# Modulated linear layers with per-token attention: another order of steps in the pipeline's first chunks, and more dummy matmuls in front of the first block

**Trace summary.** One profiled execution on the slowest core, in us unless ns is written; L12 is line 12 of the kernel. 1 busy time (PEld: TensorE's weight loads), 2 busy tenths in 40 slices (PEclk: granted clock), 3 DMA queues, 4 the chain that ended last, 5 costly groups with the idle time before them and its releaser, 6 DMA issues.

```text
span 722.6 us, 21636 instructions
## 1 busy us (share of the span) xinstructions
PE 688.8 (95%) x8886; PEld 671.1 (93%) x8886; DVE 582.7 (81%) x1048; ACT 547.6 (76%) x1072; POOL 115.6 (16%) x107
## 2 busy tenths in 40 slices
PE   7999978999999999999999999999999999989795
PEld 6999978998999999999999999999999999989685
DVE  3669877888889988888988888889988888987672
ACT  4798775777888777778887777888877778875763
POOL 2011122101111110111111101111110111111100
PEclk8999999999999999999999999999999999999999
DMA  9248676767677776777788777678777767766673
GB/s 293 88 151 193 184 207 177 203 148 203 190 215 213 205 185 202 200 205 205 205 213 207 192 209 201 188 215 217 206 187 204 203 192 204 212 176 169 183 205 116
DMA packets 229666, 140.37 MB, mean 194 GB/s; under 512 B 141248, under 2 KB 223168, under 8 KB 229568
## 3 DMA queue, kind: packets, MB, share of 16 engines
q1 hardware_dynamic: 229568, 139.00, 71.1%
HBM read 71.85 MB, written 67.11 MB: 192 GB/s over the span
## 4 chain that ended last, share of the span: by engine, by line
PE 72%; DVE 12%; ACT 8%; DMA 4%; issue 3%; SPq 1%; DVEq 0%; ACTq 0%
PE lin_ps L414 58%; PE y_ps L478 7%; PE s_ps L460 6%; DVE p_bd L805 2%; DVE x_lo L686 1%; DMA yr<-y_turned 1%; ACT p_bd L590 1%; ACT y_hi L511 1%; ACT x_hi L511 1%; DVE v L754 1%; ACT kx L502 1%; DVE y_lo L686 1%; DMA y_turned<-y 1%; DVE sc L792 1%; DMA x<-xT 1%
## 5 line engine op out<-in xcount | busy, mean ns | idle before, releaser
L414 PE MATMUL lin_ps<-x_hi,w_hi 128*128 128x256 f32 x1008 | 287.3, 285 | 6.9 <-DVE w_lo L715 3.5
L414 PE MATMUL lin_ps<-x_hi,w_lo 128*128 128x256 f32 x1008 | 282.0, 280 | 1.5 <-issue 1.5
L414 PE MATMUL lin_ps<-x_lo,w_hi 128*128 128x256 f32 x1008 | 282.2, 280 | 0.0
L414 PEld LDWEIGHTS lin_ps<-x_hi,w_hi 128*128 128x128 f32 x1008 | 190.3, 189 | 17.2 <-issue 13.7
L384 POOL COPY k_bd<-k_rhs 32x1024 f32<-32x1024 f32 x96 | 111.3, 1160 | 565.0 <-DVE k_rhs L743 561.2
L414 PEld LDWEIGHTS lin_ps<-x_lo,w_hi 128*128 128x128 f32 x1008 | 190.4, 189 | 0.0
L414 PEld LDWEIGHTS lin_ps<-x_hi,w_lo 128*128 128x128 f32 x1008 | 190.3, 189 | 0.0
L511 ACT ACTIVATE x_hi<-x,style 128x256 fp32r<-128x256 f32 x252 | 113.3, 503 | 60.0 <-DVE x L764 51.5
L414 PE MATMUL lin_ps<-y_hi,w_hi 128*128 128x256 f32 x528 | 150.3, 285 | 7.5 <-DVE y_lo L686 7.5
L686 DVE SCALAR_TENSOR_TENSOR x_lo<-x,style,x_hi 128x256 fp32r<-128x256 f32 x252 | 146.8, 634 | 12.2 <-ACT x_hi L511 12.1
L414 PE MATMUL lin_ps<-y_hi,w_lo 128*128 128x256 f32 x528 | 149.2, 283 | 0.0
(11 more groups left out here) (61 smaller groups left out, 730.6 us busy)
## 6 DMA issues: line engine op xcount, KB each, us to landing
x<-xT SPq DMA_DIRECT2D x32, 512.0 KB, 5.7
k_turned<-kx SPq DMA_DIRECT2D x32, 512.0 KB, 2.9
k_st<-k_turned SPq DMA_DIRECT2D x128, 128.0 KB, 3.1
v_turned<-k_rhs SPq DMA_DIRECT2D x32, 512.0 KB, 6.0
k_v<-v_turned SPq DMA_DIRECT2D x128, 128.0 KB, 3.6
y_turned<-y SPq DMA_DIRECT2D x128, 128.0 KB, 3.4
yr<-y_turned SPq DMA_DIRECT2D x32, 512.0 KB, 4.6
outT<-o SPq DMA_DIRECT2D x31, 512.0 KB, 4.4
```

Source lines behind the costliest of these rows:

```text
L414: mm = pe.matmul(lin_ps[:, n % NLB, 0:T], w[:, k, m * P:(m + 1) * P], r[:, k, :], start=(q == 0), stop=(q == len(passes) - 1))
```

**Starting point.**

| what | before |
|---|---|
| median of 3 runs | 726.35 us (726.1 to 727.55) |
| the profiled execution's own time | 724.39 us |
| its span | 722.6 us |
| TensorE busy | 688.8 us (95%) |
| VectorE busy | 582.7 us (81%) |
| ScalarE busy | 547.6 us (76%) |
| GpSimd busy | 115.6 us (16%) |
| DMA | 140.37 MB, mean 194 GB/s |

**Reference program.**

```python
styles = w @ (affine_w * gain).T + affine_b          # layer 0
dcoefs = rsqrt(sum((weight * styles[:, None, :])**2, axis=2) + 1e-8)
y = einsum('blc,oc->blo', x * styles[:, None, :], weight) * dcoefs[:, None, :]
x = x + clip(y + bias, -256, 256)

kx = modulated_linear(x, s, k_aff_w, k_aff_b, k_w, k_b).reshape(B, N, 16, 32)
A = softmax(einsum('bnhd,bnjd->bnhj', kx, kx) / sqrt(32), axis=-1)
out = einsum('bnhj,bnjd->bnhd', A, kx).reshape(B, N, 512)
x = x + modulated_linear(out, s, o_aff_w, o_aff_b, o_w, o_b)
```

**Change tried.** The number of dummies behind the styles of L0 goes from 10 to 24. In the fill, TensorE's list has the scores of chunk c+1 in front of the values of chunk c, and the first two O groups stand behind the K group of the same round. The SyncE list, the head of ScalarE's list and the head of VectorE's list are put in another order. `normalise` is cut in two steps, `sums` and `normalise`, which stand behind each other in the loop and in the tail, so that there the order is as it was.

```diff
@@ -57,7 +57,7 @@
     NLB = 4
     GAIN = (float(SD) ** -0.5, 1.0, 1.0)
     SCALE = float(HD) ** -0.5
-    WARM_STYLES, WARM_L0 = 9, 10
+    WARM_STYLES, WARM_L0 = 9, 24
     POOL_GROUPS = 3
     L0, K, O = range(3)
     assert HR == R == CT == 4 and TG == 8 and NG == 32 and TB == 2 * CT * QS
@@ -181,9 +181,10 @@
             + blocks(L0, 0, [2]) + one("styles", K) + blocks(L0, 0, [3]) + blocks(L0, 1) + one("norms", K)
             + blocks(K, 0) + one("styles", O) + blocks(L0, 2) + blocks(K, 1) + one("norms", O) + blocks(L0, 3)
             + one("scores", 0)
-            + blocks(K, 2) + blocks(L0, 4) + one("pv", 0) + one("scores", 1) + blocks(K, 3) + blocks(L0, 5)
-            + one("pv", 1) + one("scores", 2) + blocks(O, 0) + blocks(K, 4) + one("pv", 2) + one("scores", 3)
-            + blocks(O, 1) + blocks(K, 5) + one("pv", 3) + one("scores", 4))
+            + blocks(K, 2) + blocks(L0, 4) + one("scores", 1) + one("pv", 0)
+            + blocks(K, 3) + blocks(L0, 5) + one("scores", 2) + one("pv", 1)
+            + blocks(K, 4) + blocks(O, 0) + one("scores", 3) + one("pv", 2)
+            + blocks(K, 5) + blocks(O, 1) + one("scores", 4) + one("pv", 3))
         pe_program += [step for i in range(FIRST_LOOP, last - 1) for step in pe_steps(i)]
         pe_program += (
             blocks(L0, last - 1) + blocks(O, last - 5, [0, 1]) + blocks(K, last - 1) + blocks(L0, last)
@@ -308,21 +309,21 @@
             v_from_dram(1)
             load_x(6)
             y_to_dram(0)
-            y_from_dram(0)
             v_to_dram(2)
             k_to_dram(3)
+            y_from_dram(0)
             k_from_dram(3)
             v_from_dram(2)
             load_x(7)
             y_to_dram(1)
+            v_to_dram(3)
+            k_to_dram(4)
             y_from_dram(1)
-            v_to_dram(3)
-            store(0, 0, 1)
-            k_to_dram(4)
             k_from_dram(4)
             v_from_dram(3)
             y_to_dram(2)
             y_from_dram(2)
+            store(0, 0, 1)
             v_to_dram(4)
             for i in range(FIRST_LOOP, last - 1):
                 k_to_dram(i - 1)
@@ -632,22 +633,22 @@
                 (O, weights_squared), (3, x_hi_of, 0), (1, k_out, 0), (3, x_hi_of, 1), (1, k_out, 1), (1, k_out, 2),
                 (1, k_out, 3), (O, roots), (2, x1_hi_of, 0), (2, x1_hi_of, 1), (0, copy_keys), (3, l0_out, 0),
                 (3, l0_out, 1), (3, l0_out, 2), (3, l0_out, 3), (4, x_hi_of, 0), (4, x_hi_of, 1), (0, even_scores),
-                (2, k_out, 0), (0, exponentials), (2, k_out, 1), (2, k_out, 2), (2, k_out, 3), (1, copy_keys),
-                (3, x1_hi_of, 0), (3, x1_hi_of, 1), (4, l0_out, 0), (0, spread_some, 0), (0, spread_some, 1),
-                (0, spread_some, 2), (0, spread_some, 3), (4, l0_out, 1), (4, l0_out, 2), (4, l0_out, 3),
-                (5, x_hi_of, 0), (5, x_hi_of, 1), (0, evacuate_y, 0), (0, evacuate_y, 1), (1, even_scores),
-                (3, k_out, 0), (1, exponentials), (3, k_out, 1), (3, k_out, 2), (3, k_out, 3), (2, copy_keys),
-                (4, x1_hi_of, 0), (4, x1_hi_of, 1), (5, l0_out, 0), (1, spread_some, 0), (1, spread_some, 1),
-                (1, spread_some, 2), (1, spread_some, 3), (5, l0_out, 1), (5, l0_out, 2), (5, l0_out, 3),
-                (0, y_hi_of, 0), (0, y_hi_of, 1), (1, evacuate_y, 0), (1, evacuate_y, 1), (2, even_scores),
-                (0, o_out, 0), (2, exponentials), (0, o_out, 1), (0, o_out, 2), (0, o_out, 3), (3, copy_keys),
-                (6, x_hi_of, 0), (6, x_hi_of, 1), (4, k_out, 0), (2, spread_some, 0), (2, spread_some, 1),
-                (2, spread_some, 2), (2, spread_some, 3), (4, k_out, 1), (4, k_out, 2), (4, k_out, 3),
-                (5, x1_hi_of, 0), (5, x1_hi_of, 1), (2, evacuate_y, 0), (2, evacuate_y, 1), (3, even_scores),
-                (1, y_hi_of, 0), (1, y_hi_of, 1), (1, o_out, 0), (3, exponentials), (1, o_out, 1), (1, o_out, 2),
-                (1, o_out, 3), (5, k_out, 0), (4, copy_keys), (3, spread_some, 0), (3, spread_some, 1),
-                (3, spread_some, 2), (3, spread_some, 3), (5, k_out, 1), (5, k_out, 2), (5, k_out, 3),
-                (3, evacuate_y, 0), (3, evacuate_y, 1), (2, y_hi_of, 0), (2, y_hi_of, 1)]
+                (1, copy_keys), (2, k_out, 0), (0, exponentials), (2, k_out, 1), (2, k_out, 2), (2, k_out, 3),
+                (3, x1_hi_of, 0), (3, x1_hi_of, 1), (0, spread_some, 0), (4, l0_out, 0), (0, spread_some, 1),
+                (0, spread_some, 2), (4, l0_out, 1), (0, spread_some, 3), (4, l0_out, 2), (4, l0_out, 3),
+                (5, x_hi_of, 0), (5, x_hi_of, 1), (1, even_scores), (0, evacuate_y, 0), (0, evacuate_y, 1),
+                (3, k_out, 0), (1, exponentials), (2, copy_keys), (3, k_out, 1), (3, k_out, 2), (3, k_out, 3),
+                (1, spread_some, 0), (4, x1_hi_of, 0), (1, spread_some, 1), (5, l0_out, 0), (4, x1_hi_of, 1),
+                (1, spread_some, 2), (5, l0_out, 1), (1, spread_some, 3), (5, l0_out, 2), (5, l0_out, 3),
+                (0, y_hi_of, 0), (0, y_hi_of, 1), (2, even_scores), (6, x_hi_of, 0), (6, x_hi_of, 1),
+                (1, evacuate_y, 0), (1, evacuate_y, 1), (4, k_out, 0), (2, exponentials), (4, k_out, 1),
+                (3, copy_keys), (4, k_out, 2), (2, spread_some, 0), (2, spread_some, 1), (4, k_out, 3),
+                (2, spread_some, 2), (2, spread_some, 3), (5, x1_hi_of, 0), (5, x1_hi_of, 1), (0, o_out, 0),
+                (0, o_out, 1), (0, o_out, 2), (0, o_out, 3), (3, even_scores), (2, evacuate_y, 0), (2, evacuate_y, 1),
+                (3, exponentials), (1, y_hi_of, 0), (1, y_hi_of, 1), (5, k_out, 0), (5, k_out, 1),
+                (3, spread_some, 0), (5, k_out, 2), (3, spread_some, 1), (4, copy_keys), (3, spread_some, 2),
+                (3, spread_some, 3), (5, k_out, 3), (1, o_out, 0), (1, o_out, 1), (1, o_out, 2), (1, o_out, 3),
+                (2, y_hi_of, 0), (2, y_hi_of, 1), (3, evacuate_y, 0), (3, evacuate_y, 1)]
             act_tail = [
                 (last - 3, even_scores), (last - 1, l0_out, 0), (last - 3, exponentials), (last - 1, l0_out, 1),
                 (last - 1, l0_out, 2), (last - 1, x1_hi_of, 0), (last - 1, l0_out, 3), (last - 5, o_out, 0),
@@ -783,11 +784,13 @@
                 dve.tensor_tensor(oh, oh, x1_sb[:, c % NX1, h * half:(h + 1) * half], ALU.add).then_inc(v_out, 1)

             half = KB // 2
-            def normalise(c):
+            def sums(c):
                 dve.wait_ge(a_exp, c + 1)
                 dve.tensor_reduce(out=total[:], in_=sc[:], axis=AX_X, op=ALU.add).then_inc(v_sum, 1)
                 dve.wait_ge(v_sum, c + 1)
                 dve.reciprocal(rcp[:], total[:]).then_inc(v_rcp, 1)
+
+            def normalise(c):
                 dve.wait_ge(v_rcp, c + 1)
                 dve.tensor_tensor(sc[:], sc[:], rcp[:].unsqueeze(2).to_broadcast([P, NG, HEADS]),
                                   ALU.mult).then_inc(v_prob, 1)
@@ -809,43 +812,44 @@
             def dve_steps(i):
                 c0, c1, c2, c3, c4 = range(i, i - 5, -1)
                 return [
-                    (c2, merge_scores), (c2, subtract_maxima), (c0, make_x1, 0), (c2, normalise), (c0, make_x1, 1),
-                    (c0, x1_lo_of, 0), (c0, x1_lo_of, 1), (c2, spread_probabilities), (c1, turn_k), (c2, turn_v),
-                    (i + 1, x_lo_of, 0), (i + 1, x_lo_of, 1), (c4, finish, 0), (c4, finish, 1), (c3, y_lo_of, 0),
-                    (c3, y_lo_of, 1)]
+                    (c2, merge_scores), (c2, subtract_maxima), (c0, make_x1, 0), (c2, sums), (c2, normalise),
+                    (c0, make_x1, 1), (c0, x1_lo_of, 0), (c0, x1_lo_of, 1), (c2, spread_probabilities), (c1, turn_k),
+                    (c2, turn_v), (i + 1, x_lo_of, 0), (i + 1, x_lo_of, 1), (c4, finish, 0), (c4, finish, 1),
+                    (c3, y_lo_of, 0), (c3, y_lo_of, 1)]

             dve_head = [
                 (K, style_of), (0, make_x1, 0), (K, weights_lo, 0), (0, make_x1, 1), (0, x1_lo_of, 0),
                 (K, weights_lo, 1), (0, x1_lo_of, 1), (1, make_x1, 0), (K, demod_of), (1, make_x1, 1),
-                (2, x_lo_of, 0), (2, x_lo_of, 1), (O, style_of), (1, x1_lo_of, 0), (1, x1_lo_of, 1),
-                (O, weights_lo, 0), (2, make_x1, 0), (O, weights_lo, 1), (2, make_x1, 1), (3, x_lo_of, 0),
-                (3, x_lo_of, 1), (0, turn_k), (O, demod_of),
-                (2, x1_lo_of, 0), (2, x1_lo_of, 1), (3, make_x1, 0), (3, make_x1, 1),
-                (4, x_lo_of, 0), (4, x_lo_of, 1), (0, merge_scores), (0, subtract_maxima), (1, turn_k),
-                (0, normalise), (0, turn_v), (3, x1_lo_of, 0), (3, x1_lo_of, 1), (0, spread_probabilities),
-                (4, make_x1, 0), (4, make_x1, 1), (5, x_lo_of, 0), (5, x_lo_of, 1), (2, turn_k), (1, merge_scores),
-                (1, subtract_maxima), (1, normalise), (1, turn_v), (4, x1_lo_of, 0), (4, x1_lo_of, 1),
-                (1, spread_probabilities), (5, make_x1, 0), (5, make_x1, 1), (0, y_lo_of, 0), (0, y_lo_of, 1),
```

(36 more changed lines are left out.)

**Estimate beforehand.** The prediction took TensorE to bound the kernel, busy for 688.8 of 722.6 us. Its sum was 726.35 - 2.7 (start) - 4.0 (middle) = about 719.7 us, range 716.5 to 724.

**Effect.** The kernel now needs 1.4% less time.

| | before | changed |
|---|---|---|
| median | 726.39 us (4 runs, 726.1 to 727.55) | 716.37 us (4 runs, 714.39 to 716.79) |
| ratio | 1 | 0.9863, 95% interval 0.9831 to 0.9896 |
| span of the profiled execution | 722.6 us | 714.9 us |
| TensorE busy | 688.8 us | 693.1 us |

The kernel is 10.0 us faster (1.4%; 7.6 to 12.3 us by the interval), 0.13 us under the lower end of the predicted range. Some executions of a kernel run in a slower state; every ratio and interval here compares the others alone, while the medians of the experiments are of all runs. The page after, its first lines: TensorE is busy for longer in a shorter span, and 28 of its instructions are the new dummies.

The account below looks back on a forecast made before the run.

Parts of the forecast that it names:

- The direction: Sign of the whole kernel's change: faster, chance 0.86, against same 0.08 and slower 0.06.
- the start: TensorE's first blocks: 24 dummies keep the clock, slow 5.98 us become about 3.0; 2.7 us in the sum.
- the middle's term: TensorE's waits for probabilities, values and y_lo, 9.3 us in all: 4 us expected back from the new orders.
- The discount for overlap: Middle: TensorE 3 us earlier finds busy VectorE less ready; some of the 4 us are the start's same microseconds.
- The part after 180 us: Rest of the kernel, after 180 us: keeps its order and its pace.
- The loss that I had feared: A new list puts a step before its data; few us late in four chunks, about 729 us; slower: chance 0.06.

**Why the prediction was right in kind and too small.**

**The direction and the start were right.** I had expected 24 dummies to hold the clock through the first blocks, for 3.0 us, with a delay of 0.85 us absorbed by a wait for weights, and a net 2.7 us. scores(0) starts 2.72 us earlier in the changed kernel. The net is closer than its parts: the slow 5.98 us became 3.55 and not 3.0, and the first block was not delayed, as it starts at 11.04 us against 11.11. Before, TensorE sat idle for 2.65 us and then ran at a granted clock of 0.50 (1.2 GHz) from 13.18 to 19.16 us; afterwards the clock is 1.00 (2.4 GHz) there. The Trainium skill, "TensorE: Matmul & The Clock Gate", section "What's actually happening", says that the throttled state is the default and activity lifts it. The trace agrees: the clock falls only after the idle stretch, and with the stretch filled it does not fall. That held in all eight profiled executions: with 10 dummies the granted clock fell to 0.50 between 11 and 19 us in four of four, with 24 it stayed at 1.00 in four of four. The very first dummies also run slow, 18 in 4.15 us where 48 later ones take 5.62 us, though the profile's row of the granted clock reads 1.00 for both.

**The step that failed is the size of the middle's term.** I expected 4 of the 9.3 us of waits back, since VectorE was busy for 13.84 of 15 us and had the same amount of work. Measured: the stretch from scores(0) to pv(4) went from 89.45 to 82.50 us, so 6.95 us came back, and the listed waits in it fell from 9.24 to 1.84 us. This is the main cause of the measured gain of 10.0 us: with the new orders TensorE hardly waits for the softmax's results and for y any more. With the new orders and the old 10 dummies the stretch took 83.48 us, 6.0 less than before. The amount of VectorE's work was indeed the same (73.75 and 72.09 us busy in the stretch); what I did not count was its order. The clearest of the four chunks is chunk 2. The timeline of VectorE before, in the softmax of chunk 2:

```profile
89.29 0.75 DVE L769 SCALAR_TENSOR_TENSOR sc<-s_ps,odd_mask,sc 128x512 f32<-128x512 f32 x1 [0.35 <-ACT sc L571]
...
92.59 1.10 DVE L743 COPY k_rhs<-k_st 128x1024 f32<-128x1024 f32 x1 [1.10 <-DMA k_st<-k_turned]
...
96.17 0.68 DVE L783 TENSOR_TENSOR o<-o,x 128x512 f32<-128x512 f32 x1
97.00 2.21 DVE L686 SCALAR_TENSOR_TENSOR x_lo<-x,style,x_hi 128x256 fp32r<-128x256 f32 x4 [0.16 <-ACT x_hi L511]
99.13 0.68 DVE L783 TENSOR_TENSOR o<-o,x 128x512 f32<-128x512 f32 x1
99.73 1.66 DVE L805 TENSOR_SCALAR p_bd<-p_turned,tok_mask 128x512 f32<-128x512 f32 x4
101.32 1.29 DVE L754 STREAM_TRANSPOSE v<-k_v 128x512 f32<-128x512 f32 x2
```

The same chain in the changed kernel:

```profile
85.99 0.74 DVE L770 SCALAR_TENSOR_TENSOR sc<-s_ps,odd_mask,sc 128x512 f32<-128x512 f32 x1
...
91.04 0.71 DVE L801 STREAM_TRANSPOSE p_turned<-sc 128x512 f32<-128x512 f32 x1
91.67 1.26 DVE L755 STREAM_TRANSPOSE v<-k_v 128x512 f32<-128x512 f32 x2
92.86 1.64 DVE L808 TENSOR_SCALAR p_bd<-p_turned,tok_mask 128x512 f32<-128x512 f32 x4
```

From the merged scores to both operands of pv(2) it takes 102.61 - 89.29 = 13.3 us before and 94.50 - 85.99 = 8.5 us after. The additions of O(0) and the low parts of x, 3.6 us that no softmax needs, stood inside the chain, with a wait of 1.10 us for a transfer. In the changed kernel they stand behind it, and VectorE's part of p_bd is ready 3.3 us before TensorE starts pv(2), at 97.77 us.

In the other chunks the chain shortened less: 10.2 to 8.8 us for chunk 0, 10.5 to 10.1 for chunk 1, 12.9 to 12.2 for chunk 3. There the scores in front of the values count as well, as they start the chain earlier against its pv. With the values put first again in the changed kernel pv(0) and pv(1) waited 1.43 and 1.55 us, and pv(2) and pv(3) not at all. No run changed VectorE's order alone, so its share is read from the timelines and not shown by a run.

Chunk 3 has one more cost, the masks of p_bd, while GpSimd copies keys; the rows are of the kernel before:

```profile
116.99 3.80 POOL L384 COPY k_bd<-k_rhs 32x1024 f32<-32x1024 f32 x3 [19.24 <-DVE k_rhs L743]
117.44 4.02 DVE L805 TENSOR_SCALAR p_bd<-p_turned,tok_mask 128x512 f32<-128x512 f32 x4
```

The four masks take 4.02 us there and 1.66 us in chunk 2, where GpSimd had ended. In the changed kernel the two overlap for 2.5 us, against 3.4, and the masks take 3.19 us.

**TensorE's list by itself brings half of the gain in waits.** I had given it the gain: 1.75 us of scores in each wait, and K(4) in front of O(0) to cover the 2.7 us for y. That wait stood in front of O(1), as the timeline of the kernel before shows, right behind scores(3), which end at 106.57 us; so it is K(5) in front of O(1) that can cover it:

```profile
109.23 0.36 PE L414 MATMUL lin_ps<-y_hi,w_hi 128*128 128x256 f32 x1 [2.66 <-DVE y_lo L686]
```

With only the scores moved, the waits for pv fell from 6.6 to 0.5 us, but the others grew from 2.7 to 6.1 us; the sum fell by 2.6 us, and the stretch was shorter by 0.6 us. With K before O added, the waits for y were gone and others came, 2.4 us for the keys' copy and 1.7 us for v; the sum fell by 3.7 us and the stretch by 1.3 us, and the whole kernel took 0.9973 of the time before, no difference that its interval shows. Yet both moves are needed beside the new lists: the changed kernel without scores first waits 3.3 us longer there (and takes 87.77 us), and without K before O 7.3 us longer (91.49 us). The 7.3 us are the price of that combination: the new list of transfers reads y(1) behind the write of chunk 4's keys, which then waited 9.5 us for K(4). So the gain of the middle, 7.4 us of waits, belongs to the lists together. Which of the moves in ScalarE's, VectorE's and the transfers' lists are needed beside these two was not taken apart.

**The discount for overlap was wrong.** I had thought that a TensorE that arrives earlier finds VectorE less ready, and that some microseconds would be counted twice. With the dummies alone TensorE reached the middle 3.3 us earlier in that execution, and the waits there were 8.66 us, not more than the 9.24 before (the stretch was 1.0 us longer, at a granted clock of 0.98 against 1.00): the other engines' work waits for TensorE's results and moves forward with them.

**The part after 180 us, which I had put at no change, was not quite that.** From pv(4) to pv(6) the changed kernel gained another 1.30 us, where the kernel before stood still for 1.55 us at one matmul; the change had not been aimed at that, so this part is luck. In the tail of the profiled execution it lost 2.88 us, at a mean clock of 0.93 against 0.96; the same tail spreads over 5 us between the executions of all the kernels.

**The loss that I had feared did not come.** The strongest way to a slower kernel was a new list with a step in front of its data. None of the new lists held TensorE up by more than 1.84 us, at one place, the evacuation of kx before the last block of O(1).

**What to carry to other kernels.**

A busy share near 90% does not say that an engine has nothing to give: look for work inside a chain that the chain does not need, and count the chain from its first input to its last output (13.3 against 8.5 us in the clearest chunk here, with the same steps for the softmax). In a pipeline's fill, moving a step in one engine's list mostly moves the wait to the next head of line (2.6 us of waits gone with one move and 3.7 with two, of the 7.4 of all lists together), so the lists have to be reordered together. Idle time in front of the first real matmuls costs more than it seems when the clock is slower after it. Here the idle 2.65 us themselves could not be saved, as the weights came no earlier (the first block started at 11.04 and 11.11 us), but the slower clock behind them could: dummies that reach right up to the first block made 3.55 us of 5.98.

**What the runs showed of the hardware.**

**A stall at one place in TensorE's stream.** In all four executions with 10 dummies TensorE stopped at the same matmul behind scores(6), the sixth of its block, for 1.55 to 1.93 us, with nothing in the trace that released it; the rows are of the kernel before and of the new orders alone:

```profile
170.83 0.28 PE L414 MATMUL lin_ps<-x_hi,w_lo 128*128 128x256 f32 x1 [1.55 <-issue]
```

```profile
164.82 0.28 PE L415 MATMUL lin_ps<-x_hi,w_lo 128*128 128x256 f32 x1 [1.80 <-issue]
```

None of the four executions with 24 dummies has it: pv(4) to pv(6) takes 41.5 to 42.5 us there, and 43.3 to 45.1 us with 10. The stall follows the position in the instruction stream and not the time (164.8 to 170.8 us) nor the order of the fill. A second such stall, at the 60th matmul of one group of scores near 441 us, lasted 0.48, 3.09 and 2.76 us in three of the four executions with 10 dummies and is in none with 24. That points to the loading of instructions, which 28 more of them shift; this is argued, not shown. It would explain why the dummies alone gave 4.8 us where the start explains 2.6 to 3.3.

**The clock also falls in the middle, and not in each execution.** With scores first alone the granted clock was 0.50 behind the wait of 3.63 us:

```profile
107.00:110.00 3.00, 3.00 (x14) 3.00 (x15) 2.66 (x5) 0.08 (x1) 0.00 (x0) 0.50 0.87 185
```

TensorE was idle from 104 to 107 us and started 14 matmuls in the next 3.0 us, where it starts some 25 at full clock (48 in 5.8 us). The Trainium skill, "TensorE: Matmul & The Clock Gate", section "HAM oscillation — how this bites in real kernels", tells that work behind a long enough wait begins at the slow clock; this trace and the one with O before K again (0.73 in O(1), behind 7.8 us) agree. But the kernel before had a wait of 2.66 us there and kept its clock, so a wait makes the fall possible and does not fix it. Nor does its length alone decide: in front of the last block of O(1) the changed kernel waited 1.84 us and kept its clock, and with the values first again TensorE waited 1.81 us at the same place and was granted 0.72 from 116 to 122 us. The mean granted clock of the single runs of the kernel before lay between 0.981 and 0.995, that of the changed kernel between 0.990 and 0.995.
